# Second attention of a small vision tower: heads paired over row halves, division moved to the contexts

**Trace summary.** The page is one execution under the profiler, slowest core; times in us unless marked ns, Lnnn a source line. Parts: engine busy times, 40 slices in busy tenths (PEclk is TensorE's granted clock), DMA queues, the critical chain, the costliest instruction groups (busy, mean ns, idle before and its releaser), DMA issues.

```text
span 289.1 us, 7360 instructions; the slowest of 8 cores (286.0 to 289.2 us)
## 1 busy us (share of the span) xinstructions
PE 268.7 (93%) x2710; PEld 230.7 (80%) x2710; DVE 107.4 (37%) x294; ACT 107.3 (37%) x295; POOL 63.2 (22%) x82
## 2 busy tenths in 40 slices
PE   7999989998998999998999899999998979999895
PEld 7888975896688999987589668899997746788774
DVE  2436337334635312213733462530221465442431
ACT  2234136331733312402633173331241548871440
POOL 7200114110310322210411130032352024520000
PEclk9999999999999999999999999999999999999968
DMA  6999999996325699895419633348500000000000
GB/s 151 289 270 235 303 278 302 301 295 224 126 85 165 149 210 248 234 298 174 169 35 299 224 102 65 101 94 196 160 2 0 3 1 2 0 0 2 3 1 14
DMA packets 29138, 42.00 MB, mean 145 GB/s; under 512 B 13520, under 2 KB 21392, under 8 KB 29104
## 3 DMA queue, kind: packets, MB, share of 16 engines
q1 hardware_dynamic: 28960, 41.34, 49.7%
q10 hardware_dynamic: 144, 0.20, 0.2%
HBM read 41.43 MB, written 0.10 MB: 144 GB/s over the span
## 4 chain that ended last, share of the span: by engine, by line
PE 85%; issue 4%; DVE 3%; ACT 2%; DMA 2%; SPq 0%; DVEq 0%; ACTq 0%
PE bank L1195 81%; DMA ring<-in_weights 2%; PE bank L1398 2%; PE bank L1648 1%; DVE big L1017 1%; ACT big L795 1%; ACT qT L719 1%; DVE mx L1121 0%; DVE kz L1109 0%; DVE xn L883 0%; ACT rstd L614 0%; DVE ug L965 0%; DVE mx L1125 0%; ACT rstd L616 0%; DVE big L1185 0%
## 5 line engine op out<-in xcount | busy, mean ns | idle before, releaser
L1195 PE MATMUL bank<-big,ring 128*128 128x130 f32 (+1 forms) x640 | 67.9, 287 | 1.5 <-ACT big L828 0.8
L1195 PEld LDWEIGHTS bank<-big,ring 128*128 128x128 f32 (+1 forms) x640 | 61.7, 176 | 6.4 <-issue 4.4
L1195 PE MATMUL bank<-xn,ring 128*128 128x130 f32 (+1 forms) x384 | 35.2, 278 | 0.0
L1195 PEld LDWEIGHTS bank<-xn,ring 128*128 128x128 f32 (+1 forms) x384 | 33.4, 189 | 1.0
L589 POOL TENSOR_TENSOR big<-big 128x390 f32<-128x390 f32 x16 | 17.6, 1117 | 62.9 <-ACT big L768 31.5
L1195 PE MATMUL bank<-ug,ring 128*128 128x130 f32 (+1 forms) x288 | 28.7, 282 | 0.7 <-DVE ug L965 0.6
L1195 PEld LDWEIGHTS bank<-ug,ring 128*128 128x128 f32 (+1 forms) x288 | 25.7, 189 | 2.8 <-issue 1.8
L1075 DVE TENSOR_TENSOR big<-big 128x390 f32<-128x390 f32 x16 | 12.1, 769 | 42.2 <-ACT big L768 35.4
L768 ACT ACTIVATE big<-bank 128x390 f32<-128x390 f32 x32 | 13.7, 501 | 36.3 <-PE bank L1195 36.3
L1195 PE MATMUL bank<-mean_of 128*128 128x128 f32 x118 | 18.7, 311 | 1.6 <-DVE mean_half L845 1.6
L570 POOL TENSOR_TENSOR big<-big,mx 65x390 f32<-65x390 f32 x16 | 13.4, 835 | 29.8 <-DVE mx L979 29.8
(11 more groups left out here) (193 smaller groups left out, 358.4 us busy)
## 6 DMA issues: line engine op xcount, KB each, us to landing
ring<-in_weights SPq DMA_DIRECT2D x51, 576.0 KB, 6.8
ring<-in_weights SPq DMA_DIRECT2D x19, 384.0 KB, 6.3
ring<-in_weights SPq DMA_DIRECT2D x10, 64.0 KB, 4.9
ring<-in_weights SPq DMA_DIRECT2D x4, 128.0 KB, 4.2
ring<-in_weights SPq DMA_DIRECT2D x1, 480.0 KB, 6.7
ring<-in_weights SPq DMA_DIRECT2D x1, 292.0 KB, 2.8
ring<-in_weights SPq DMA_DIRECT2D x6, 48.0 KB, 4.1
ring<-in_weights SPq DMA_DIRECT2D x3, 96.0 KB, 3.7
```

The source lines that it names most:

```text
L1195: return pe.matmul(dst, lhs, rhs, start=start, stop=stop)
```

**Starting point.**

| what | value |
|---|---|
| time, three runs | 291.91, 288.97, 292.59 us (median 291.91) |
| profiled execution: time, span | 291.36 us, 289.1 us |
| spans of the cores, clocks | 286.0 to 289.2 us, granted clock 0.988 to 1.000 |
| busy over the span: TensorE, weight loads, VectorE, ScalarE, GpSimd | 93%, 80%, 37%, 37%, 22% |
| chain that ended last: TensorE, issue, VectorE, ScalarE, DMA | 85%, 4%, 3%, 2%, 2% |
| L603, GpSimd's division, 65 x 522 | 11 times, mean 1054 ns |
| first scores of the second attention; projection of the contexts | start at 232.68 us; start at 262.66 us |
| 232.5 to 258.5 us: busy TensorE, VectorE, ScalarE, GpSimd | 23.84, 14.00, 19.13, 11.62 us of 26.00; granted clock 1.00 |

**Task.**

```python
def _L1_attn_ref(x, sc_token, W_qkv, W_proj, b_proj):
    B, N, C = x.shape
    H = 12
    Dh = C // H
    scale = Dh ** (-0.5)
    xt = jnp.concatenate([x, jnp.broadcast_to(sc_token, (B,) + sc_token.shape[1:])], axis=1)
    N1 = xt.shape[1]
    qkv = (xt @ W_qkv).reshape(B, N1, 3, H, Dh)
    q = qkv[:, :, 0].transpose(0, 2, 1, 3)
    k = qkv[:, :, 1].transpose(0, 2, 1, 3)
    v = qkv[:, :, 2].transpose(0, 2, 1, 3)
    attn = jax.nn.softmax(jnp.einsum('bhqd,bhkd->bhqk', q, k) * scale, axis=-1)
    out = jnp.einsum('bhqk,bhkd->bhqd', attn, v)
    out = out.transpose(0, 2, 1, 3).reshape(B, N1, C)
    out = out[:, :N, :]
    return out @ W_proj + b_proj
```

**Modification.** A unit is now two heads of one group whose 32-row blocks lie in opposite row halves (0 and 2, or 1 and 3), and each score matmul uses only its 64 rows. The exponentials stay undivided and without their sums. Values are padded to tiles of 32 columns per head with a column of ones, so that a head's context and its sum land in the 32 rows of its own block, in one bank for all of an image; a product with `pick` spreads the sums over the block. The inverse is made by logarithm and exponential on ScalarE, and contexts are multiplied by it per image: for the last group of the second image the sums come from matmuls with ones ahead of its values, for the others GpSimd multiplies. Transposes are copied out by ScalarE (even units) and VectorE (odd units). The keep-warm matmuls in the last units and ahead of the projection are gone, the projection runs group by group, and queries, values and the column of inverse deviations use other banks. The diff, without its semaphore declarations and part of its context:

```diff
         yT = qT[:, NG:2 * NG, :]
+        bR = qT[:, 0:NG, :]
+        pick = ug_next[:, 0, 0:128]
         vz = v[:, :, 0:HEADS * HP].rearrange("p i (h d) -> p i h d", h=HEADS)
         ...
         BU = HB * IMAGES
-        DVE_UNITS = (BU - 1,)
+        PAIRS = [(0, g, k) for k in range(2) for g in range(NG)] + [(1, g, k) for g in range(NG) for k in range(2)]
         AHEAD = 3
         ...
-        def unit_and_sums(u):
-            i, s = divmod(u, HB)
-            return bP[:, i, 2 * s:2 * s + 2, 0:KEYS], sm[:, i, 2 * s:2 * s + 2].unsqueeze(2).broadcast_to([N, 2, KEYS])
         def undivided(u):
-            return 2 * (u % HB) % HG < 2
+            return PAIRS[u][2] == 0
         ...
-        def own_head(u, x):
-            i, s = divmod(u, HB)
-            h = 2 * s + x
-            r = slice(h % HG * HP, (h % HG + 1) * HP)
-            return yT[r, h // HG, i * N:(i + 1) * N], bank[r, 7, x * N:(x + 1) * N]
+        def heads_of(u):
+            i, g, k = PAIRS[u]
+            return [(g * HG + x, slice(x * HP, (x + 1) * HP)) for x in (k, k + 2)]
+        def context(i, g0=0, g1=NG):
+            return yT[:, g0:g1, i * N:(i + 1) * N], bank[:, 7, (i * NG + g0) * N:(i * NG + g1) * N].rearrange("p (g n) -> p g n", g=g1 - g0)
+        NORMED = ((0, 0, NG), (1, 0, NG - 1), (1, NG - 1, NG))
+        R_BANKS = (6, 1, 3)
         ...
             pool.memset(v[:, :, :], 0.0).then_inc(c_mem, 1)
+            pool.wait_ge(c_mem, 6)
+            pool.memset(v[:, :, 0:2 * HEADS * HP].rearrange("p i (h d) -> p i h d", d=HP)[:, :, :, DH:DH + 1], 1.0).then_inc(c_mem, 1)
         ...
             pool.memset(bP[:, :, :, KEYS:], 0.0)
-            for u in range(BU):
-                if u in DVE_UNITS:
-                    continue
-                pool.wait_ge(b_inv, u + 1)
-                p, x = unit_and_sums(u)
-                pool.tensor_tensor(p, p, x, ALU.mult).then_inc(b_nrm, 1)
+            pool.tensor_copy(pick.rearrange("p (x c) -> p x c", x=HG), ident[:, DH::HP].unsqueeze(2).broadcast_to([128, HG, HP])).then_inc(c_mem, 1)
+            for k in range(2):
+                i, g0, g1 = NORMED[k]
+                pool.wait_ge(b_inv, k + 1)
+                pool.wait_ge(b_raw, k + 1)
+                y, _ = context(i, g0, g1)
+                pool.tensor_tensor(y, y, bR[:, g0:g1, i * N:(i + 1) * N], ALU.mult).then_inc(b_nrm, 1)
         ...
-            def own_blocks(a0, a1, src, signal):
-                for h in range(a0, a1):
+            def own_blocks(heads, src, signal):
+                for h in heads:
                     r = slice(h * HP, (h + 1) * HP)
         ...
             act.wait_ge(a_qr, 1)
-            own_blocks(0, 1, q3, a_qa)
+            own_blocks(range(0, 1), q3, a_qa)
             act.wait_ge(c_v, 2)
         ...
-            act.wait_ge(c_mem, 6)
+            act.wait_ge(c_mem, 7)
             for g in range(NG):
         ...
             act.wait_ge(b_qkv, 2)
-            own_blocks(0, 2, bank[:, 3], b_qa)
+            own_blocks((0, 2), bank[:, 6], b_qa)
             act.wait_ge(b_qkv, 3)
-            act.activation(rq[:, :], bank[0:N, 6, 0:IMAGES], ACT.Copy, scale=DH ** -0.5).then_inc(b_rq, 1)
+            act.activation(rq[:, :], bank[0:N, 7, IMAGES * D:IMAGES * D + IMAGES], ACT.Copy, scale=DH ** -0.5).then_inc(b_rq, 1)
             act.wait_ge(b_rq, 1)
             def exps(u):
-                i, s = divmod(u, HB)
+                i, s = u // HB, 2 * (u % HB)
                 act.wait_ge(b_mx, u + 1)
                 for k in range(2):
-                    h = 2 * s + k
-                    last = act.activation(bP[:, i, h, 0:KEYS], bank[0:N, 2 * (u % AHEAD) + k, 0:KEYS], ACT.Exp,
-                                          scale=rq[:, i:i + 1] if undivided(u) else 1.0, bias=mx[:, i, h:h + 1], accum_out=sm[:, i, h:h + 1])
+                    last = act.activation(bP[:, i, s + k, 0:KEYS], bank[0:N, 2 * (u % AHEAD) + k, 0:KEYS], ACT.Exp,
+                                          scale=rq[:, i:i + 1] if undivided(u) else 1.0, bias=mx[:, i, s + k:s + k + 1])
                 last.then_inc(b_ex, 1)
+            def inverse(k):
+                i, g0, g1 = NORMED[k]
+                act.wait_ge(b_sum, k + 1)
+                power_of(bR[:, g0:g1, i * N:(i + 1) * N], bank[:, R_BANKS[k], 0:(g1 - g0) * N].rearrange("p (g n) -> p g n", g=g1 - g0), -1.0, 0.0, 1.0, b_inv)
         ...
                 exps(u)
-            for u in range(BU + 1):
-                if u < BU:
-                    act.wait_ge(b_pt, u + 1)
-                    act.activation(bPT[:, u % 2].rearrange("p t n -> p (t n)"), bank[0:SCH, transposed_bank(u), 0:KT * 2 * N],
-                                   ACT.Copy).then_inc(b_pa, 1)
-                if u + AHEAD < BU:
-                    exps(u + AHEAD)
-                if u >= 1:
-                    act.wait_ge(b_y, u)
-                    dst, src = own_head(u - 1, 0)
-                    act.activation(dst, src, ACT.Copy).then_inc(b_ya, 1)
+            for u in range(0, BU, 2):
+                act.wait_ge(b_pt, u + 1)
+                act.activation(bPT[:, 0].rearrange("p t n -> p (t n)"), bank[0:SCH, transposed_bank(u), 0:KT * 2 * N],
+                               ACT.Copy).then_inc(b_pa, 1)
+                for k in (u + AHEAD, u + AHEAD + 1):
+                    if k < BU:
+                        exps(k)
+                if u == BU - 4:
+                    inverse(0)
+            inverse(1)
+            inverse(2)
             for c in range(2):
         ...
-            dve.wait_ge(c_mem, 6)
+            dve.wait_ge(c_mem, 7)
             dve.wait_ge(f_res, 2)
         ...
             dve.wait_ge(b_qkv, 2)
-            for h in range(2, HG):
+            for h in (1, 3):
                 r = slice(h * HP, (h + 1) * HP)
                 dve.scalar_tensor_tensor(qz[r, :, :, h * N:(h + 1) * N],
-                                         bank[r, 3, 0:NG * T].rearrange("p (g i n) -> p g i n", g=NG, i=IMAGES), DH ** -0.5,
+                                         bank[r, 6, 0:NG * T].rearrange("p (g i n) -> p g i n", g=NG, i=IMAGES), DH ** -0.5,
                                          by_token(slice(h * HP, (h + 1) * HP)), ALU.mult, ALU.mult).then_inc(b_qd, 1)
-            dve.wait_ge(b_qkv, 3)
-            dve.tensor_copy(vp[:, :, :, 0:DH], bank[0:N, 5, 0:IMAGES * D].rearrange("p (i h d) -> p i h d", i=IMAGES, h=HEADS)
-                            ).then_inc(b_vd, 1)
             def largest(u):
-                i, s = divmod(u, HB)
+                i, s = u // HB, 2 * (u % HB)
                 dve.wait_ge(b_s, u + 1)
                 b0 = 2 * (u % AHEAD)
-                m = mx[:, i, 2 * s:2 * s + 2]
+                m = mx[:, i, s:s + 2]
                 last = dve.tensor_reduce(m, bank[0:N, b0:b0 + 2, 0:KEYS], AX.X, ALU.max, negate=True)
         ...
-            def inverse(u):
-                i, s = divmod(u, HB)
-                dve.wait_ge(b_ex, u + 1)
-                x = sm[:, i, 2 * s:2 * s + 2]
-                dve.reciprocal(x, x).then_inc(b_inv, 1)
-                if u in DVE_UNITS:
-                    dve.wait_ge(b_inv, u + 1)
-                    p, x = unit_and_sums(u)
-                    dve.tensor_tensor(p, p, x, ALU.mult).then_inc(b_nrmd, 1)
-            for u in range(AHEAD):
+            def raw(k):
+                dve.wait_ge(b_y, (HB, 2 * HB - 2)[k])
+                dve.tensor_copy(*context(*NORMED[k])).then_inc(b_raw, 1)
+            largest(0)
+            dve.wait_ge(b_qkv, 3)
+            dve.tensor_copy(vp[:, :, :, 0:DH], bank[0:N, 7, 0:IMAGES * D].rearrange("p (i h d) -> p i h d", i=IMAGES, h=HEADS)
+                            ).then_inc(b_vd, 1)
+            for u in range(1, AHEAD):
                 largest(u)
-                if u:
-                    inverse(u - 1)
-            for u in range(BU + 1):
+            for u in range(BU):
                 if u + AHEAD < BU:
                     largest(u + AHEAD)
-                if u + AHEAD - 1 < BU:
-                    inverse(u + AHEAD - 1)
-                if u >= 1:
-                    dve.wait_ge(b_y, u)
-                    dve.tensor_copy(*own_head(u - 1, 1)).then_inc(b_yd, 1)
+                if u % 2:
+                    if u == BU - 1:
+                        raw(1)
+                    dve.wait_ge(b_pt, u + 1)
+                    dve.tensor_copy(bPT[:, 1].rearrange("p t n -> p (t n)"), bank[0:SCH, transposed_bank(u), 0:KT * 2 * N]).then_inc(b_pd, 1)
+                if u == HB:
+                    raw(0)
+            i, g0, g1 = NORMED[2]
+            dve.wait_ge(b_y, BU)
+            dve.wait_ge(b_inv, 3)
+            y, x = context(i, g0, g1)
+            dve.tensor_tensor(y, x, bR[:, g0:g1, i * N:(i + 1) * N], ALU.mult).then_inc(b_end, 1)
             for c in range(2):
         ...
             wait(pe, l_xc, 2, 2)
-            keys_and_queries(4, wk, 3, loaded(pe, "b_q"), xc, 2, (b_qkv, b_qkv))
```

(104 more changed lines are left out.)

**After the run.** Run time went up by 1.4%.

The changed kernel takes 295.34 us (median of 4 runs, 294.8 to 295.9) against 291.7 us before; the ratio is 1.0136, 95% interval 1.0095 to 1.0176. It is slower by 1.4%, where 286.0 us was forecast.

A forecast was written before the change was run, and what follows sets the result against it. TensorE was taken to set the loop's pace, with VectorE the next limit after the change. 291.9 less 4.5 (loop) and 2 (ramp) plus 0.4 (end) gave 285.8, so about 286.0 us, range 282.5 to 289.5.

The forecast's parts named there:

- The unit: Second attention's loop: two heads repeat every 1.7 us instead of 2.17, with VectorE and order waits as next limit.
- TensorE's own pieces: Loop: scores, transposes and values of one unit together cost TensorE about 1.65 us.
- The ramp's gain: First units: no wait for GpSimd's division (1.05 us), reciprocals and two leading score pairs shorter; estimated gain 2 us.
- The whole gain: Whole kernel: 4.5 us from the loop and 2 from the ramp, less 0.4 at the end; 291.9 to about 286.0 us.
- The scores: Loop: score matmuls on 64 rows in opposite row halves take about 0.5 us a unit instead of 1.09.
- The values: Loop: twelve passes of 65 columns replace six of 130, 0.7 to 0.85 us against 0.81, no gain.
- a wait that the prediction named: Loop: order waits on VectorE, its maximum (0.70 us) ahead of its eviction, add to its 1.1 to 1.2 us a unit.
- The loop as a whole: Nine to ten steady units of the second attention gain 0.47 us each, 4.5 us together.
- The end: Before the last projection: sums (1.5 us) and inverse (about 0.9) against about 2 us removed; net 0 to -0.5, summed as 0.4 loss.
- The other side: Loop: small value passes and shared eviction order hold a unit at 2.3 us; longer tail, 294 us; no separate chance given.

**Why the prediction was wrong.**

**The step that failed** is one that the sum did not have: the prediction priced each piece of a unit at the durations of a full clock, 1.7 us in all, and took the clock as given. The main cause of the outcome is that TensorE's granted clock falls to 0.50 at about 238 us and stays there for some 30 us, on all eight cores. A unit of two heads then takes 2.68 us instead of the 2.17 of before, and the second attention from first scores to projection 34.13 us instead of 29.98. When ten otherwise useless 128x128 matmuls filled the thin places ahead of the loop, the clock stayed at 1.00, the same loop ran at 1.75 us a unit and the kernel took 284.88 us (ratio 0.974 to before, 0.9672 to 0.9809).

**Why the clock fell.** The change makes scores on 64 rows, two heads side by side. In the ramp, the first units, three units of scores go out and TensorE then waits for the first exponentials. There the change cuts the leading scores from 2.8 to 1.54 us and lengthens the longest wait from 0.89 to 1.60 us. With the scores of the first five units at full height again and those of the loop as changed, the clock held and the kernel took 283.8 us (ratio 0.9715, 0.966 to 0.9771). Idle time alone isn't the cause: with the 1.60 us filled by six matmuls, TensorE was busy 2.78 of the 4 us behind 234 us, more than the 2.71 before the change, its longest wait was 0.83 us, and still five to eight of the eight cores fell in each of four executions (294.95 us).

The Trainium skill, page "TensorE: Matmul & The Clock Gate", Part 1 and the table of its section "Why this matters for your kernels", has two states of TensorE's clock gate, 1.2 and 2.4 GHz, and names idle gaps between bursts as what loses the faster one. The rows agree with the two states (1.00 and 0.50). On idle gaps they ask for more, since a ramp with a longest wait of 0.83 us lost the clock and that of before, with 0.89 us, did not.

**Rows in use.** With the ten fill matmuls on 64 rows instead of 128, 11 of 24 cores in three executions lost the clock, by their mean clocks of 0.936 to 0.953, on both dies; on 128 rows none of 32 did (0.988 and more). At its thinnest such a ramp was busy 1.25 of 2 and 2.99 of 4 us, the one before the change 1.07 and 2.47, with no fall. This speaks for the rows in use as well as the busy time, though only about half of the cores show it. What exactly the chip counts, and why some cores kept the clock and others did not, stays open.

**Why it did not come back.** With the scores of the loop at full height and those of the ramp on 64 rows, all cores fell, and all had the full clock again within about 3 to 10 us; 288.8 us in one run. In the changed kernel the loop shows TensorE busy 14.00 of 14.00 us and 0.50 throughout.

**What the prediction had right, at a full clock.** The unit was put at 1.7 us and is 1.75. In part that is luck: TensorE's own pieces were put at 1.65 us and take 1.53 (0.59, 0.48 and 0.46), and a wait of 0.40 us in every second unit brings the mean back up. The ramp's gain was put at 2 us: first transposes come 3.73 us after the first scores instead of 5.18, and the scores themselves start 1.42 us behind the first matmul of the values' projection instead of 1.87. The whole gain was put at 5.9 us, and 6.9 was measured with the ramp filled (between the slowest cores of the two profiled executions 5.7, 289.2 to 283.5 us). The scores, put at 0.5 us, start 0.59 us ahead of the transposes, against 0.93 before. The Trainium skill, page "TensorE: Matmul & The Clock Gate", Part 3, says that matmuls in different row groups run at the same time. The trace agrees in part: 0.59 us is well under 0.93, but more than half of it.

**Mis-sized.** The values were put at 0.7 to 0.85 us, "no gain", by the spacing of 65-column passes in another stage. Twelve passes took 0.46 us, against 0.81 before. The two heads' tiles lie in different column blocks here; no run shows whether that is the reason. In its place came a wait that the prediction named: TensorE waits 0.40 us for VectorE's eviction in every second unit, as VectorE takes the next maximum (0.70 us) first. The loop as a whole gained less than the 4.5 us of the sum: with the ramp filled, the first to the last transposes take 18.25 us (235.65 to 253.90) instead of 21.79 (237.86 to 259.65), a gain of 3.5. The end, put at a loss of 0.4 us, gained 0.4: from the last transposes to the projection 2.63 us instead of 3.01.

**The other side.** The way to a slower kernel that was named, a unit held at 2.3 us by small passes and the order of evictions and 294 us in all, is not what happened, though its time is near the measured one; at a full clock that unit ran at 1.75 us. The measured 295.34 us lies above the upper end of the forecast's range, 289.5 us, which stood on a spread of unit times and had no clock in it.

**What to carry to other kernels.**

When a change makes TensorE's work shorter or smaller ahead of a wait, read the clock row of the page first and ask what the work was holding up: here the leading scores got 1.3 us shorter, and the kernel took 295.34 us instead of the 284.88 that it took with the clock kept. Keep the full-height form where TensorE waits anyway (the ramp), and the packed form where it is the limit (the loop): that pair took 283.8 us, the lowest median of all that ran. A loop of small tiles that starts at half clock can be 100% busy and stay there, so what runs just ahead of it is worth more than it takes.

**What the runs showed of the hardware.**

- A loop of 64-row scores, 65-column transposes and 32-column values held a full clock for 14 us when it came into it with one (busy 12.72 of 14.00 us at 1.00) and kept half a clock for some 30 us when it came with half (busy 14.00 of 14.00 at 0.50). The same loop runs at 1.75 or at 2.68 us a unit.
- Each core falls by itself: with six fill matmuls core 6 kept the clock and took 284.2 us beside seven at 290.7 to 293.4.
- Rows in use seem to count, and not only busy time: ten fill matmuls on 64 rows left 11 of 24 cores at half clock, on 128 rows none of 32, with TensorE busy 3.01 to 3.25 and 3.20 to 3.26 us in the same three stretches of 4 us on core 0.
- Of TensorE's pieces, half a clock stretches all: scores to transposes from 0.59 to 1.07 us, transposes to values from 0.48 to 0.82, values to scores from 0.46 to 0.79.
